# Row statistics one head earlier, and loads of the first turned rows between the last transposing transfers

### What is the reference?

```python
ln, xn = layernorm(layernorm(x)) * g_lat + b_lat, layernorm(ctx) * g_media + b_media
q = ln @ Wq + bq
k, v = split(concat([xn, ln], 1) @ Wkv + bkv)          # 333 keys a batch
attn = softmax(q @ k.T / sqrt(128))                      # per head
x = x + tanh(g_xattn) * (attn @ v @ Wo + bo)
h = layernorm(x)                                         # 4096 rows
comb = weights of the 2 best of 8 experts, one group of 4  # sigmoid router
routed = sum_e comb[:, e] * (silu(h @ w_gate[e]) * (h @ w_up[e])) @ w_down[e]
shared = (silu(h @ sw_gate) * (h @ sw_up)) @ sw_down
out = x + tanh(g_ffn) * (routed + shared)
```

### What does the change do?

Two edits and one change of bookkeeping.

1. In the table `LATER`, `stats` goes from 2 to 1: in batches 1 to 13 DVE runs `statistics(b + 2)` in the step of head 1 and no longer in that of head 2.
2. The four loads of `rows_turned`, with the two waits ahead of them, become `first_turned()`, which SP runs in batch 15 at head 6, between `turn_high` and `turn_low`.
3. Piece 0 of the feed-forward split counts in the semaphore `wlo_pool` (whose five earlier counts are of weight pieces split in batch 0) and no longer in `flo_ready`; `first_gate_up` waits for the sixth count of it.

```diff
-LATER = dict(..., media=3, stats=2, mstats=5)
+LATER = dict(..., media=3, stats=1, mstats=5)
...
+            def first_turned():
+                sp.wait_ge(x2t_out, 16 * 2 * ROUTED)
+                sp.wait_ge(qk_projected, 2 * STEPS)
+                for d in range(2):
+                    for part, w in ((0, k.w_hi), (1, k.w_lo)):
+                        sp.dma_start(k.near_slot(w, d).bitcast(F32), k.turned[part, d]).then_inc(k.kept_in[d], 16)
...
                     turn_high(b, h)
+                    if b == BATCH - 1 and h == 6:
+                        first_turned()
                     turn_low(b, h)
...
-            sp.wait_ge(x2t_out, 16 * 2 * ROUTED)
-            sp.wait_ge(qk_projected, 2 * STEPS)
-            for d in range(2):
-                for part, w in ((0, k.w_hi), (1, k.w_lo)):
-                    sp.dma_start(k.near_slot(w, d).bitcast(F32), k.turned[part, d]).then_inc(k.kept_in[d], 16)
...
             def split_ffn_lo(n):
-                ... ALU.subtract).then_inc(flo_ready, 1)
+                ... ALU.subtract).then_inc(flo_ready if n else wlo_pool, 1)
...
             def first_gate_up(d):
-                pe.wait_ge(flo_ready, 1)
+                pe.wait_ge(wlo_pool, len(POOL_LO) + 1)
```

More of the change, by code:

```diff
@@ L37 @@
 FIRST = dict(recip=1, z0=2, z12=3, turn0=4, turn1=5, hi=5, lo=6, media=4, stats=6, mstats=6)
-LATER = dict(recip=0, z0=1, z12=2, turn0=3, turn1=4, hi=4, lo=5, media=3, stats=2, mstats=5)
+LATER = dict(recip=0, z0=1, z12=2, turn0=3, turn1=4, hi=4, lo=5, media=3, stats=1, mstats=5)
 VG_FIRST = {0: 1, 1: 2, 2: 3, 3: 4, 5: 5}
@@ L554, in split_ffn_lo @@
                 pool.wait_ge(fhi_ready, n + 1)
-                pool.tensor_tensor(k.early(n, "lo"), k.early(n, "raw"), k.early(n, "hi").bitcast(F32), ALU.subtract).then_inc(flo_ready, 1)
+                pool.tensor_tensor(k.early(n, "lo"), k.early(n, "raw"), k.early(n, "hi").bitcast(F32),
+                                   ALU.subtract).then_inc(flo_ready if n else wlo_pool, 1)
             def split_lo(n):
```

### What did one profiled run look like?

The page is one execution under the profiler, slowest core; times in us unless marked ns, Lnnn a source line. Parts: engine busy times, 40 slices in busy tenths (PEclk is TensorE's granted clock), DMA queues, the critical chain, the costliest instruction groups (busy, mean ns, idle before and its releaser), DMA issues. The chain is left out here.

```text
span 928.9 us, 21998 instructions
## 1 busy us (share of the span) xinstructions
PE 875.2 (94%) x6288; PEld 812.8 (88%) x6288; DVE 690.8 (74%) x1846; ACT 656.7 (71%) x1699; POOL 679.0 (73%) x1030
## 2 busy tenths in 40 slices
PE   4799999999999999999999999999999859999995
PEld 3699999989999999999999999999999748899985
DVE  4667768787877787787878787887787638777774
ACT  5687778777877878787877777777777732365652
POOL 3776657686868686868686878787877855777576
PEclk9999999999999999999999999999999979999998
DMA  7565668545444534354435363435454437798792
GB/s 217 134 148 139 170 135 169 140 95 95 92 107 81 115 74 113 81 109 86 111 77 118 73 124 70 118 79 108 84 109 78 100 97 247 241 341 260 202 306 97
DMA packets 255702, 123.98 MB, mean 133 GB/s; under 512 B 213740, under 2 KB 235487, under 8 KB 255584
## 3 DMA queue, kind: packets, MB, share of 16 engines
q1 hardware_dynamic: 244864, 101.18, 48.1%
q0 software_dynamic: 8064, 21.25, 6.3%
q10 hardware_dynamic: 2656, 0.14, 0.2%
HBM read 39.87 MB, written 33.63 MB: 79 GB/s over the span
## 5 line engine op out<-in xcount | busy, mean ns | idle before, releaser
L508 POOL TENSOR_TENSOR pn<-prob,rinv 128x333 f32<-128x333 f32 x256 | 185.8, 750 | 138.9 <-DVE rinv L1059 138.5
L515 POOL TENSOR_TENSOR pl<-pn,ph 128x333 f16<-128x333 f32 x256 | 202.2, 813 | 0.0
L665 ACT ACTIVATE prob<-ps_s,nmax 128x333 f32<-128x333 f32 x128 | 69.2, 540 | 102.7 <-DVE nmax L866 98.1
L659 ACT ACTIVATE ph<-prob,rinv 128x333 f16<-128x333 f32 x256 | 134.7, 590 | 0.5 <-DVE rinv L1059 0.4
L860 DVE SCALAR_TENSOR_TENSOR v_lo<-ps_g,vscale,v_hi 128x512 f16<-128x512 f32 (+1 forms) x96 | 71.7, 747 | 48.3 <-ACT v_hi L651 46.9
L1230 PE MATMUL ps_ar<-pth,v_hi 128*128 128x256 f16 (+1 forms) x384 | 106.1, 276 | 1.2 <-DVE o_lo L1026 1.2
L1230 PE MATMUL ps_ar<-pth,v_lo 128*128 128x256 f16 (+1 forms) x384 | 104.5, 272 | 0.0
L1230 PE MATMUL ps_ar<-ptl,v_hi 128*128 128x256 f16 (+1 forms) x384 | 104.3, 272 | 0.0
L665 ACT ACTIVATE prob<-ps_g,nmax 128x333 f32<-128x333 f32 x128 | 69.1, 539 | 29.1 <-DVE nmax L866 29.1
L1230 PE MATMUL ps_k<-ln_hi,w_hi 128*128 128x334 f32 x256 | 82.0, 320 | 3.0 <-DVE ln_lo L1143 3.0
L677 ACT ACTIVATE o_hi<-ps_ar,bvs 128x256 fp32r<-128x256 f32 x128 | 61.1, 477 | 30.3 <-PE ps_ar L1230 30.0
(11 more groups left out here) (390 smaller groups left out, 3214.0 us busy)
## 6 DMA issues: line engine op xcount, KB each, us to landing
xin<-by_first SPq DMA_DIRECT2D x32, 130.0 KB, 3.3
xin<-by_second SPq DMA_DIRECT2D x14, 260.0 KB, 3.5
x_all<-in_x_dram SPq DMA_DIRECT2D x7, 512.0 KB, 4.3
rows_turned<-x2t_hi SPq DMA_DIRECT2D x13, 256.0 KB, 2.4
rows_turned<-x2t_lo SPq DMA_DIRECT2D x13, 256.0 KB, 2.4
w_hi<-rows_turned SPq DMA_DIRECT2D x13, 256.0 KB, 2.9
w_lo<-rows_turned SPq DMA_DIRECT2D x13, 256.0 KB, 3.4
x_all<-by_first SPq DMA_DIRECT2D x12, 260.0 KB, 4.5
```

The source lines that it names most:

```text
L508: pool.tensor_tensor(pn[:, i, 0:KEYS], prob[:, h % 2, i, 0:KEYS], rinv[:, h % 2, i:i + 1].to_broadcast([P, KEYS]), ALU.mult).then_inc(norm ...
L515: pool.tensor_tensor(pl[:, h % 2, i, 0:KEYS], pn[:, i, 0:KEYS], ph[:, h % 2, i, 0:KEYS], ALU.subtract).then_inc(pl_ready, 1)
L659: act.activation(ph[:, par, i, 0:KEYS], prob[:, par, i, 0:KEYS], ACT.Identity, scale=rinv[:, par, i:i + 1]).then_inc(ph_ready, 1)
L665: act.activation(prob[:, h % 2, i, 0:KEYS], ps_s[i][:, 0:KEYS], ACT.Exp, bias=nmax[:, h % 2, i:i + 1], accum_out=rsum[:, i:i + 1]).then_in ...
```

### How long did it take before?

| | us |
|---|---|
| median of 3 runs (928.57 to 930.33) | 928.83 |
| the profiled execution, its own time | 930.75 |
| its span, first to last instruction | 928.9 |
| PE busy | 875.2 |
| DVE busy | 690.8 |
| ACT busy | 656.7 |
| POOL busy | 679.0 |

### What happened to the run time?

Faster: a run takes 1.1% less time than it did.

The changed kernel takes 919.38 us (median of 4 runs, 916.26 to 920.81), that before 929.23 on the same chip (4 runs, 928.57 to 930.33). The ratio is 0.9888, with an interval of 0.9861 to 0.9916. On two more chips it came to 0.9884 (0.9865 to 0.9904) and 0.9906 (0.9891 to 0.9920).

What follows compares the result with a forecast made beforehand. PE's own work bounds the steady run, apart from 6.35 us of waits at head 5 and a 9.27 us hole at the end of attention. Terms 3.05 + 7.25 = 10.3 us off 928.83 give 918.5 us, range 914.8 to 922.0.

Steps and rivals of the forecast that it cites:

- The sum: Whole kernel: 3.05 us from the statistics plus 7.25 from the loads give 10.3 us, a time of 918.5 us.
- part 2: End of attention: early loads bring the close forward 7.85 us, less 0.6 for the clock, 7.25 us; bounds 4.55 to 8.15.
- Part 1: Scores of head 5, batches 2 to 13: moving the statistics gives 0.24 us in eleven batches and 0.41 in batch 2, 3.05 us.
- The delay of 0.41: First maximum of head 2 on DVE: the moved pair makes it 0.41 us late, and this goes through the whole step.
- Batch 2: Scores of head 5 in batch 2: DVE had 0.89 us idle, so the pair fits and the 0.41 us wait goes whole.
- The first hole: PE before the first gate-up: the wait shrinks from 9.27 us to 1.5 us.
- POOL's gap of 5.48 us: POOL's five splits at the end of attention: they run without this gap, finishing with 0.9 us of cover before the barrier.
- `ptl` of head 7 ends the wait: `attend` of head 7: its own transfer, issued at 745.35 and landing in 3.0 us, lets it start at 748.35, 7.85 us earlier.
- the hole of 2 to 3 us: PE before `attend` of head 7: a new idle stretch of 2 to 3 us, named as a sign that the forecast is right.
- 4.78 us: PE from the first gate-up through `attend` of head 6: 27 matmuls take this as before, ending at 747.3 at the latest.
- the 3.3 that the prediction named as a sign against it: `ptl` of head 7: landing later than 3.3 us after its issue would show the forecast wrong.
- The clock: `attend` of head 7 to the last output projection: a fall to half level costs 0 to 1.9 us, taken as 0.6.

Runs made afterwards that it cites:

- Experiment 4: The changed kernel with a second pair of the same statistics at head 1, written to an unread tile: 926.61 us, ratio 0.9952 to the kernel before.
- experiment 3: The changed kernel with the statistics at head 0 in place of head 1: 917.30 us, ratio 0.9853 to the kernel before.
- experiment 2: The changed kernel with the statistics back at head 2, so only the loads are early: 924.12 us, ratio 0.9922 to the kernel before.
- experiment 7: The changed kernel with only the first pair of loads early and the statistics at head 0: 915.23 us, ratio 0.9847 to the kernel before.
- experiment 8: The changed kernel with statistics at head 0, loads ahead of both transposing transfers of head 6, some splits handed out differently: 914.65 us, ratio 0.9835.
- first run of 6: The changed kernel with only the first pair of loads early, the second behind head 7's last transposing transfer: 916.19 us, ratio 0.9852.
- experiment 6: The changed kernel with only the first pair of loads early, run twice: 916.19 us (0.9852), then on a third chip 918.52 us (0.9896).

### Why was the prediction right, step by step?

**The sum.** 10.3 us were forecast; the medians give 9.85, 9.56 and 9.68 on the three chips. It isn't one part's error that hides the other's: each part, measured alone, agrees with its term, 3.9 (2.5 to 5.3) for 3.05 and 7.3 (4.9 to 9.6) for 7.25. Inside part 2, though, two deviations cancelled, and that was luck, as told below.

**Part 1.** From `base` to the maximum of head 2 the forecast was 0.77 us, and it is 0.76. From there to the maximum of head 3 it was 6.10, as in batch 14, and it is 6.07 (439.20 to 445.27). The delay of 0.41 does go through, and the distance at head 5 comes to 0.27, which is 0.25 beyond the regular 0.02 where 0.30 was expected. So the term is a little too small: 0.30 us a batch (45.30 to 45.00), not 0.24. Batch 2 lost its wait whole. The wait doesn't sit at any other head. Experiment 4 shows how little slack there is, and experiment 3 where slack was to be had.

**Part 2.** The first hole: 1.5 us forecast, 1.66 by the idle time. `attend` of head 7 was to start 7.65 us after the last `attend` matmul of the steady run (748.35 less 740.70); it started 7.79, 7.73 and 8.30 after it in the three executions. From there to the barrier it was 5.75 again in two of them and 6.67 in the second. The close was to shrink from 21.25 to 14.0; it took 13.54, 14.4 and 14.05. POOL's gap of 5.48 us is gone and its cover held, 1.09 us for the 0.9 forecast.

**What was off inside it.** The step "`ptl` of head 7 ends the wait" isn't what the three traces of the change show, and the hole of 2 to 3 us that was to stand before `attend` of head 7 isn't there: the hand-over from head 6, 1.18 us, released that `attend`. In the first trace `ptl` of head 6 landed 5.2 us after its issue (735.76), not 4.4, with none of the four loads landed when it was issued, so `attend` of head 6 was late by 1.16 us and the hand-over came behind it. It cost nothing on top, because the sum had allowed 4.78 us, the time at a low clock, for gate-up to `attend` of head 6, and that work ran at full clock, which made up for the late `ptl`: its end was to come 747.3 - 740.70 = 6.6 us after the steady run, and so it does (741.88 + 0.27 - 735.54). Two deviations that cancel are luck; and as the prediction had the hand-over at 748.5 "or sooner" beside 748.35 for the transfer, it mattered little which came last. In experiments 2, 3, 4, 7 and 8, and in the first run of 6, the transfer of head 7 does end the wait; in 2, 3 and 4 it served PE 3.99, 3.70 and 4.46 us after its issue, later than the 3.3 that the prediction named as a sign against it, and the closes took 14.37, 15.11 and 15.54 us where 14.0 was forecast.

**The clock.** The price of 0.6 us (0 to 1.9) is seen as a range over executions: none in the first trace of after, whose granted clock stays at 1.00 through the whole close; in the second the 1.2 GHz level covers `attend` of head 7, and its way to the barrier is 6.7 us for 5.75; in the third it reaches from the gate-up to `attend` of head 6, and head 7 starts 0.5 us later. Over all traces with loads early at head 6, the three closes at 1.00 throughout took 13.22 to 13.54 us, and the seven with a stretch at half level 13.86 to 15.54, though not all of that need be the clock's doing. The whole close of the first, then windows of the second and of the third:

```profile
735.54:749.08 13.54, 8.06 (x63) 6.81 (x60) 5.23 (x10) 7.18 (x14) 12.45 (x13) 1.00 0.53 116
```

```profile
744.00:745.00 1.00, 0.67 (x4) 0.51 (x5) 0.18 (x1) 0.70 (x2) 1.00 (x2) 0.50 0.00 0
```

```profile
741.00:742.00 1.00, 1.00 (x6) 1.00 (x6) 1.00 (x1) 0.00 (x0) 1.00 (x2) 0.50 0.50 76
```

The Trainium skill, page "TensorE: Matmul & The Clock Gate", Part 1, warns of long idle gaps, and by it the shorter holes would leave the clock up; one of these three executions agrees, the other two don't, so a small price was the better choice.

**What was not seen.** The next block was taken as unchanged. It took 165.3, 167.8 and 166.55 us after, 166.95 before, where TensorE stood at half level around 764 us, which it doesn't in the first execution of after. The waits of PE in it (749 to 914 us of the first execution, 751 to 919 of the second) show where it moves:

```profile
PE ps_x L2360 <- DMA xin<-by_second: 2.1, 1, 2.1
PE ps_x L2360 <- DMA x_all<-by_first: 1.5, 1, 1.5
```

```profile
PE ps_x L2360 <- DMA xin<-by_second: 2.8, 1, 2.8
PE ps_x L2360 <- DMA x_all<-by_first: 2.6, 1, 2.6
```

Two transfers are waited for 1.8 us longer in sum in the second, and behind them TensorE runs at half level, at 815 to 818 and 880 to 883 us, where the first execution stays at 1.00. Neither is touched by the change; this is part of the spread of its runs, 916.3 to 923.8 us, and no gain or loss of it.

### What carries over to other kernels?

A small job that is moved pays at the new place what doesn't fit into the idle time there: compare the idle time just ahead of every step that is chained to the end (here 0.19 us at head 2, 0.61 at head 1, for a job of 0.66) and put it where it fits whole. A load that ends a stretch and waits only for its turn in a queue belongs ahead of transfers that wait for late data, but what is queued behind it is then the next to be late: here the first hole fell from 9.3 to 1.7 us, and taking away the rest of it (experiment 8) mostly moved the wait to the transposing transfers. On an engine whose instructions overlap, read lost time from the distance of starts, since 0.25 us a batch appeared in no list of waits.

### What was not expected of the hardware?

The granted clock of TensorE fell in some executions and not in others after holes of like size: in the three executions of the changed kernel the first hole was 1.66, 1.60 and 1.93 us, and the level fell not at all, close to 744 us (behind the second and third hole) and at 740 us (in the gate-up). In experiment 3 the 2.47 us before `attend` of head 7 were followed by some three microseconds at half level; the 2.25 and 2.17 us there in the first run of 6 and in 7 were not. The mean granted clock of an execution goes along with its time: over the 10 executions of experiment 6's kernel from 0.994 (913.87 us) to 0.986 (924.55 us). In the changed kernel it does so only loosely (919.76 us at 0.986, 920.81 at 0.992).

The landing of a transposing transfer depended on the loads queued ahead of it: `ptl` of head 6 took 2.9 to 3.0 us from issue to landing behind 512 KB (experiments 6 and 7), no more than the 2.7 to 3.3 of the earlier trace rows, and 4.2 to 5.2 behind 1 MB (after, and experiments 2, 3 and 4). But the last one of all, issued 3.1 to 3.3 us behind the transfer before it and with the early loads landed, served PE 2.83 and 2.82 us after its issue in the first run of 6 and in 7, and 3.70, 3.99 and 4.46 in experiments 3, 2 and 4; in experiment 8, issued 1.8 us behind, 4.55. In these four late cases the trace shows a packet of the queue `instruction`, 0.02 MB, within 2.8 us of the issue, and in the three traces of after and those of 6 and 7 it shows none there. DMA queues, experiment 2, 745.10 to 747.92 us (packets, MB, share):

```profile
q8 instruction: 1, 0.02, 2.7%
```

That this packet holds the transfer back wasn't tried; what makes the spread stays open.
